# Score products by 64-row pairs and groups of four slots in a fused cross-attention, distance-attention and expert kernel

**Trace summary.** One profiled execution on the slowest core, in us unless ns is written; L12 is line 12 of the kernel. 1 busy time (PEld: TensorE's weight loads), 2 busy tenths in 40 slices (PEclk: granted clock), 3 DMA queues, 4 the chain that ended last, 5 costly groups with the idle time before them and its releaser, 6 DMA issues. The chain is left out here.

```text
span 1161.3 us, 33359 instructions
## 1 busy us (share of the span) xinstructions
PE 1071.6 (92%) x13853; PEld 785.4 (68%) x13853; DVE 806.5 (69%) x1178; ACT 898.3 (77%) x1608; POOL 691.5 (60%) x603
## 2 busy tenths in 40 slices
PE   5789999999999999999999999999999898766698
PEld 3467777777777777776767676767777787542355
DVE  5978686867677777767686868686867657565322
ACT  5788878787888888888888888888888786589543
POOL 5566666666666666666666666666776555346023
PEclk9999999999999999999999999999999999776689
DMA  9201010101010101010101010101040110000000
GB/s 328 58 19 38 20 39 20 38 20 38 21 38 20 39 20 38 20 39 20 38 20 39 20 38 20 39 20 38 20 138 20 25 50 26 2 1 1 1 1 19
DMA packets 32487, 42.00 MB, mean 36 GB/s; under 512 B 2874, under 2 KB 26962, under 8 KB 32338
## 3 DMA queue, kind: packets, MB, share of 16 engines
q1 hardware_dynamic: 32338, 39.88, 12.6%
HBM read 22.57 MB, written 0.52 MB: 20 GB/s over the span
## 5 line engine op out<-in xcount | busy, mean ns | idle before, releaser
L1860 POOL TENSOR_TENSOR psums<-probs 128x512 f16<-128x512 f32 x512 | 590.0, 1163 | 337.4 <-ACT probs L1536 177.4
L1536 ACT ACTIVATE probs<-ps 128x512 f32<-128x512 f32 x512 | 304.3, 598 | 55.3 <-PE ps L1361 54.6
L1674 DVE TENSOR_REDUCE m_part<-ps 128x2 f32<-128x1024 f32 x256 | 311.9, 1221 | 30.1 <-PE ps L1310 27.1
L1361 PE MATMUL ps<-q,k 128*128 128x256 f16 x1024 | 252.6, 274 | 0.0
L1359 PE MATMUL ps<-q,k 128*128 128x256 f16 x1024 | 252.6, 274 | 0.0
L1534 ACT ACTIVATE probs<-ps 128x512 f16<-128x512 f32 x384 | 228.6, 595 | 29.9 <-PE ps L1361 26.1
L1376 PE MATMUL ps<-v_sb,probs 128*128 128x65 f16 x2048 | 242.2, 194 | 10.2 <-issue 8.6
L1379 PE MATMUL ps<-v_sb,probs 128*128 128x64 f16 x2048 | 240.1, 192 | 0.0
L1381 PE MATMUL ps<-v_sb,psums 128*128 128x65 f16 x2048 | 239.2, 194 | 0.0
L1376 PEld LDWEIGHTS ps<-v_sb,probs 128*128 128x128 f16 x2048 | 189.3, 98 | 62.4 <-issue 41.6
L1664 DVE TENSOR_TENSOR k<-ps,k 64x512 f16<-64x512 f32 x256 | 176.2, 688 | 51.7 <-ACT k L1491 47.5
(11 more groups left out here) (235 smaller groups left out, 1624.1 us busy)
## 6 DMA issues: line engine op xcount, KB each, us to landing
k<-k SPq DMA_DIRECT2D x64, 256.0 KB, 3.7
ctx_hi<-in_L_ffn_W_dram SPq DMA_DIRECT2D x2, 2048.0 KB, 10.7
wqk_raw<-in_L_xattn_w_q_dram SPq DMA_DIRECT2D x16, 128.0 KB, 3.5
wqk_raw<-in_L_xattn_w_k_dram SPq DMA_DIRECT2D x16, 128.0 KB, 3.5
probs<-in_ctx_dram SPq DMA_DIRECT2D x4, 512.0 KB, 7.4
wv_raw<-in_L_xattn_w_v_dram SPq DMA_DIRECT2D x16, 128.0 KB, 3.4
k<-in_ctx_dram SPq DMA_DIRECT2D x4, 512.0 KB, 9.8
wo_raw<-in_L_xattn_w_o_dram SPq DMA_DIRECT2D x16, 128.0 KB, 3.1
```

The costliest lines, as they stand in the source:

```text
L1361: mm = pe.matmul(ps[:, SC + s % 2, cols], k2[:, par, h, keys], q2[:, par, h, :], start=False, stop=True)
L1536: nc.scalar.activation(p_raw[:, s % NX, :, :], scored, ACT.Exp, scale=XSCALE) \
L1674: nc.vector.tensor_reduce(m_part[:, j, t, :], ps[:, bank:bank + 2, :], AX.X, ALU.max) \
L1860: nc.gpsimd.tensor_tensor(p_lo[:, s % NP, :, :].rearrange("p h q -> p (h q)"), p_raw[:, s % NX, :, :].rearrange("p h q -> p (h q)"), p_hi[ ...
```

**Starting point.**

- time, median of 3 runs (lowest to highest): 1162.96 us (1162.23 to 1164.67)
- profiled execution: 1163.09 us, span 1161.3 us
- TensorE products busy: 1071.6 us (92%)
- TensorE weight loads busy: 785.4 us (68%)
- ScalarE busy: 898.3 us (77%)
- VectorE busy: 806.5 us (69%)
- GpSimd busy: 691.5 us (60%)
- DMA: 42.00 MB, of which q1 39.88 MB, 12.6% of 16 engines

**Reference program.**

```python
x = x + xattn(layernorm(x), ctx, ctx)      # 16 heads of 64
    # q = x @ w_q; k = ctx @ w_k; v = ctx @ w_v
    # softmax(q k^T / 8) v, then @ w_o
x = x + attn(layernorm(x))                 # 16 heads of 16
    # softmax(-arccosh(hyperbolic distance(q, k))) v, then @ wo.T
x = x + ffn(layernorm(x))                  # best of 8 experts per token
    # gelu(x @ W1[e] + b1[e]) @ W2[e] + b2[e]
```

**Change tried.** Keys and queries are stored with both heads one above the other, once as a high part and once as a low part. A score is then three 64-row products for each head (high with high, high with low, low with high), the two heads in the two row halves, into two banks, one a head; each bank holds two slots. The shift comes from one more 64-row product a head of 512 columns, with a constant tile and the rows of maxima. Steps but the last go by groups of four slots: a maxima unit, two pairs of slots, the second maxima unit, a chunk of values, a chunk of the next step's keys, and the weighted values of the group before. Exponentials are made once in fp32, over two slots of one head; their fp16 high part is then a copy from it (three of four by ScalarE, one by VectorE, where before ScalarE made a second exponential for three of four). The DMA copies of the keys and the constant rows beside them are gone. The last step goes by pairs of slots, and holds seven chunks of values instead of five. The buffers of the second and third block are placed anew, and some expert splits move later.

```diff
-SC = 0
+SCORE_BANKS = ((0, 1), (3, 4))
 ACC = 2
-PM = 3
+FREE = 3
 PK = 4
 PV = 5
 MX = 6
+SIDE = 7
 TURNED = 2
 EARLY = 2
-ROWS_AT = (6, 12, 18, 24)
-LATER_AT = {1: (2, 0), 2: (2, 1), 4: (3, 0), 6: (3, 1), 7: (4, 0), 9: (4, 1), 11: (5, 0), 13: (5, 1),
-            15: (6, 0), 17: (6, 1), 19: (7, 0), 20: (7, 1)}
-
-
-
-CHUNKS = (("k", 0), ("k", 1), ("v", 3), ("k", 2), ("k", 3), ("v", 4), ("k", 4), ("v", 5),
-          ("k", 5), ("v", 6), ("k", 6), ("k", 7), ("v", 7), ("v", 0), ("v", 1), ("v", 2))
-K_AT = {2 * p + 1: j for p, (what, j) in enumerate(CHUNKS) if what == "k"}
-V_AT = {2 * p + 1: j for p, (what, j) in enumerate(CHUNKS) if what == "v"}
-AHEAD = max(j for p, (what, j) in enumerate(CHUNKS) if what == "v" and p >= 13) + 1
-MAX_AT = {3: 0, 5: 1, 7: 2, 8: 3, 10: 4, 12: 5, 13: 6, 14: 7, 16: 8, 18: 9, 20: 10, 21: 11,
-          23: 12, 24: 13, 26: 14, 28: 15}
-Q_AT, OT_AT, Y_AT, M_AT = 0, 7, 12, 30
-LAG = 3
-OUT_AT, NORM_AT = LAG, LAG + 1
-ACT_HI = tuple(s for s in range(TK // P) if s % 4 != 1)
-DVE_HI = tuple(s for s in range(TK // P) if s not in ACT_HI)
-TURN_AT = {14: 0, 17: 1, 23: 2, 26: 3}
-XT_AT, VARIANCE_AT, ROOT_AT, NORMALISED_AT = 20, 13, 16, 17
+PERIODS = SLOTS // 4
+PAIRS_A_STEP = SLOTS // 2
+LATER_AT = {q: q + EARLY for q in range(KCH - EARLY)}
+OT_IN, Y_IN, SPLIT_V_IN, SPLIT_K_IN, Q_IN = 1, 2, 3, 4, 6
+TURN_IN = {3: 0, 4: 1, 5: 2, 6: 3}
+VARIANCE_IN, ROOT_IN, NORMALISED_IN, XT_IN = 3, 4, 5, 7
+OUT_AT, NORM_AT, OT_AT, Y_AT = 4, 5, 7, 12
+BY_ACT = (0, 2, 3)
...
-        k1 = sb("k1", [P, B, 2, TK], FP16)
-        k2 = sb("k2", [P, B, 2, TK], FP16)
-        q1 = sb("q1", [P, B, 2, TQ], FP16)
-        q2 = sb("q2", [P, B, 2, TQ], FP16)
+        k_p = sb("k_p", [P, B, 2, TK], FP16)
+        q_hi = sb("q_hi", [P, 3, TQ], FP16)
+        q_lo = sb("q_lo", [P, 3, TQ], FP16)
+        m_row = sb("m_row", [P, B, TQ], FP16)
+        level = sb("level", [P, P], FP16)
+        spare = sb("spare", [P, TK * 2])
...
             def maxima(u, n, par):
 
                 j, t = divmod(u, 2)
-                pe.wait_ge(s_kh, n * (2 * KCH) + 2 * (j + 1))
+                pe.wait_ge(s_kh, n * KCH + j + 1)
                 if u == 0:
                     pe.wait_ge(s_qh, n + 1)
-                if (n, u) == (0, 0):
-                    pe.wait_ge(s_ql, 1)
                 if n:
                     pe.wait_ge(s_red, n * NU + u)
                 else:
                     at_least(pe, s_red, u - 1)
-                bank = MX if n or t == 0 else SC
+                if (n, u) == (0, 0):
+                    pe.wait_ge(s_ql, 1)
+                if n and t == 0:
+                    pe.wait_ge(s_kl, n * KCH + j + 1)
+                if n == 1 and t == 0:
+                    at_least(pe, s_cl, min(2 * j - 1, NC * len(LATER_AT)))
+                if n == STEPS - 1 and t == 0 and j - 1 in TURN_IN:
+                    pe.wait_ge(s_ac, TURN_IN[j - 1] + 1)
+                bank = MX if n or t == 0 else SCORE_BANKS[0][0]
                 for h in range(2):
                     rows = slice(64 * h, 64 * h + 64)
-                    mm = pe.matmul(ps[:, bank + 1 - h, :], q1[rows, par, h, t * P:(t + 1) * P],
-                                   k1[rows, par, h, 512 * j:512 * (j + 1)], start=True, stop=True)
+                    mm = pe.matmul(ps[:, bank + 1 - h, :], q_hi[rows, n % 3, t * P:(t + 1) * P],
+                                   k_p[rows, par, 0, 512 * j:512 * (j + 1)], start=True, stop=True)
                 mm.then_inc(s_mx, 1)
 
...
-            def scores(g, s, n, par):
-
-                at_least(pe, s_exp, g - 1)
-                if s == 0:
-                    pe.wait_ge(s_mr, n + 1)
-                    pe.wait_ge(s_kl, n * KCH + KCH)
-                if (n, s) == (1, 0):
-                    pe.wait_ge(s_const, 9)
-                if s % (SLOTS // 2) == 0:
-                    pe.wait_ge(s_k2[2 * s // SLOTS], (n + 1) * 32)
-                keys = slice(s * P, (s + 1) * P)
-                for h in range(2):
-                    cols = slice(h * TQ, (h + 1) * TQ)
-                    pe.matmul(ps[:, SC + s % 2, cols], k1[:, par, h, keys], q1[:, par, h, :],
-                              start=True, stop=False)
-                    mm = pe.matmul(ps[:, SC + s % 2, cols], k2[:, par, h, keys], q2[:, par, h, :],
-                                   start=False, stop=True)
+            def shifts(n, pairs):
+
+                for pair in pairs:
+                    for h in range(2):
+                        rows = slice(64 * h, 64 * h + 64)
+                        pe.matmul(ps[:, score_bank(n, pair, h), :].rearrange("p (k q) -> p k q", k=2),
+                                  level[rows, :], m_row[rows, n % 2, :].unsqueeze(1).to_broadcast([64, 2, TQ]),
+                                  start=True, stop=False, skip_group_check=True)
+
+            def scores(n, pair, par):
+
+                for k in range(2):
+                    s = 2 * pair + k
+                    keys, cols = slice(s * P, (s + 1) * P), slice(k * TQ, (k + 1) * TQ)
+                    for i, (k_part, q_part) in enumerate(((0, q_hi), (0, q_lo), (1, q_hi))):
+                        for h in range(2):
+                            rows = slice(64 * h, 64 * h + 64)
+                            mm = pe.matmul(ps[:, score_bank(n, pair, h), cols], k_p[rows, par, k_part, keys],
+                                           q_part[rows, n % 3, :], start=False, stop=(i == 2),
+                                           skip_group_check=True)
                 mm.then_inc(s_sc, 1)
+
+            def scores_begin(n):
+                pe.wait_ge(s_mr, n + 1)
+                pe.wait_ge(s_kl, n * KCH + KCH)
+                pe.wait_ge(s_ql, n + 1)
+                if n == 0:
+                    pe.wait_ge(s_kl, KCH + 1)
+
...
+            def pv_before(n, q, slots):
+
+                for s in slots:
+                    g = (n * PERIODS + q - 1) * 4 + s
+                    if g >= 0:
+                        pv(g, g % SLOTS, g // SLOTS)
+
             def step(n):
-                par, b, more, first = n % 2, ORDER[n][1], more_after(n), n == 0
+                par, b, first = n % 2, ORDER[n][1], n == 0
+                for q in range(PERIODS):
+                    at_least(pe, s_exp, 4 * (n * PERIODS + q))
+                    if q == 0:
+                        scores_begin(n)
+                    maxima(2 * q, n + 1, 1 - par)
+                    shifts(n, (2 * q,))
+                    scores(n, 2 * q, par)
+                    shifts(n, (2 * q + 1,))
+                    scores(n, 2 * q + 1, par)
+                    maxima(2 * q + 1, n + 1, 1 - par)
+                    values_bank_free(n, q)
+                    project_v(q, n, par, b, PV)
+                    m, j = divmod((n + 1) * KCH + q + 1, KCH)
+                    if m < STEPS:
+                        pe.wait_ge(s_red, (n + 1) * NU + 2 * q + 2)
+                        project_k(j, m, m % 2, ORDER[m][1], MX)
+                    else:
+                        pe.wait_ge(s_red, (n + 1) * NU + 2 * q + 2)
+                        project_v(0, n + 1, 1 - par, ORDER[n + 1][1], MX)
+                    if first and q in LATER_AT:
+                        transposes_later(q, LATER_AT[q], 0)
+                    if n == DONE0 and q in TURN_IN:
+                        pe.wait_ge(s_red, (n + 1) * NU + 2 * q + 2)
+                        turn_weights(pe, TURN_IN[q])
+                    if q == PERIODS - 1:
+                        max_rows(n + 1)
+                    pv_before(n, q, (0, 1))
+                    if first and q in LATER_AT:
+                        transposes_later(q, LATER_AT[q], 1)
+                    if q == Y_IN and not first:
+                        project_o(n - 1, 1 - par)
+                    if q == Q_IN and n + 2 < STEPS:
+                        project_q(n + 2, par, ORDER[n + 2][1])
+                    if n == DONE0 and q == XT_IN:
+                        transposes_batch(pe, 0)
+                    pv_before(n, q, (2, 3))
+                    if q == OT_IN and not first:
+                        turn_output(n - 1)
+
...
+                for pair in range(PAIRS_A_STEP):
+                    pe.wait_ge(s_exp, 2 * (n * PAIRS_A_STEP + pair))
+                    if pair == 0:
+                        scores_begin(n)
+                    shifts(n, (pair,))
+                    scores(n, pair, par)
+                    beside(2 * pair)
+                    q, half = divmod(pair, 2)
+                    if q + 1 < KCH:
+                        if half == 0:
+                            values_bank_free(n, q + 1)
+                        project_v(q + 1, n, par, b, PV, (half,))
+                    pv_before(n, q, (2 * half, 2 * half + 1))
+                    beside(2 * pair + 1)
...
             def take_k(j, n, par, bank):
                 act.wait_ge(s_k, n * KCH + j + 1)
-                for h in range(2):
-                    rows = slice(64 * h, 64 * h + 64)
```

(205 more changed lines are left out.)

312 lines of the change are left out of this document (106 added, 206 removed).

**Outcome.** Change in run time: -3.0%.

The kernel after takes 1128.86 us (1126.64 to 1129.92, four runs) where the kernel before took 1162.93 us: a ratio of 0.9702 with a 95% interval of 0.9684 to 0.9721, 34 us. The profiled executions have spans of 1127.6 and 1161.3 us.

What follows compares the result with a forecast made beforehand. TensorE was taken to set the pace, losing time in switches between full-row and 64-row products; 120 groups times 0.21 gain 25 us, about 3 are lost, perhaps 2 come back: 1139 us, range 1115 to 1170.

Steps and rivals of the forecast that it cites:

- The main cause: Fifteen overlapping steps: switching between full-row and 64-row products loses about 0.42 us per four slots; one visit fewer saves 0.21.
- Alternating 64-row products with a weight load each: New scores on TensorE: 64-row pairs stream four slots as fast as before; the risk was that they don't overlap fully.
- The slower forecast: Incomplete overlap of 64-row products, or a ScalarE chain setting 7.1 us groups: 1193 us at 0.25 us a group; slower 0.15.
- The chain over the other engines: Per group: maxima and first scores 1.3, eight ScalarE operations, VectorE's key part 0.69, waits: 6.2 to 6.5 against TensorE's 6.6 us.
- the groups in which the chain might win: Groups that also split weights or turn outputs: there the chain over the other engines may outlast TensorE's period.
- the full-height copies: Keys' copies on ScalarE and VectorE: one operation instead of two halves (0.69 us each on VectorE); those engines aren't the limit.
- The length of a group: Four slots in the overlapping steps before the change: about 6.84 us, from 76 maxima products in 130 us.
- The sum: Whole kernel: 120 groups times 0.21 is 25 us gained, about 3 lost, perhaps 2 back from the first stage: about 1139 us.
- the first stage: The kernel's first stage: gives perhaps 2 us back.
- the last step and for extra waits: Last step, where each pair switches alone and expert splits move late, and extra waits: about 3 us lost.

**Why the prediction was right, and where its steps were off.**

**The main cause was named and is shown.** The prediction was 1139 us (1115 to 1170) on the ground that TensorE sets the pace and loses time whenever it goes from full-row products to 64-row products and back. The time is 1128.9 us, 34 below the kernel before, and the main cause is that the change halves the visits to 64-row products, from 16 to 8 a step. A visit alone cost 0.096 us on the way in and 0.104 on the way out, 0.200. In thirteen equal steps a step went from 57.01 to 55.05 us; 1.7 of these 1.96 us are bare changes (3.2 us a step before, 1.5 after), and 0.2 are waits around them (1.0 before, 0.8 after). Two kinds of run show that it is the change of row halves. In the kernel before, units of two full-row products one after the other, twice the streaming, made it only 0.8% slower (9 us, where the streaming alone would be over 50), and in the median both gaps were gone. In the kernel after, one value product moved in among the scores of each group, no work added, made it 27 us slower, and two made it 58 slower. Some three quarters of that is the changes, 0.20 us each; the rest is a longer wait for VectorE's reduction of the maxima, as the moved product no longer stands before the keys' products. The Trainium skill, "TensorEngine Tiling (Array Packing)", section "Tiling Modes", under "Key Properties", says that "Changing tiling mode (not just tile) drains the TensorE". By that rule the trace agrees: 0.1 us each way, and none between 64-row products of the two halves.

**Alternating 64-row products with a weight load each stream in full.** This was the way in which it could have become slower. Pairs of 256 columns start every 0.109 us, one pair for one full-row product, and the scores of four slots take 1.74 us as they did before. The slower forecast did not come.

**The chain over the other engines was rightly called close, but its path and length were off.** The prediction had it run over eight ScalarE operations and VectorE's key part and end at 6.2 to 6.5 us of a group in which TensorE works for 6.6, and it held that the copying engines aren't the limit. The traces show another path: the second maxima unit, VectorE's reduction of it, the six products of the next keys, ScalarE's copy of their high part, VectorE's low part, and the next maxima unit. The keys' first product starts 0.057 us after the reduction's end in all 80 groups read, about 0.04 us later than TensorE could, while ScalarE stands idle for 0.23 us before its copy of the keys in 60 of the 80. In four of the eight groups of a step, those in which TensorE has no output to turn or project, no queries and no rows of maxima to make, the chain wins: the unit waits about 0.115 us for the keys' low part, and the group takes 6.64 us, of which some 6.49 are TensorE's own. Two of these four also split weights and take as long as the other two, and the group that turns an output does not wait, so the prediction's guess of the groups in which the chain might win was off. When the keys' copies were again made in two halves, 1.30 us longer in the chain, all eight groups took 7.94 us and the kernel 1259 us, 127 more. So the full-height copies, told of as a relief on engines that don't limit, are needed for the new order to run near TensorE's pace. The kernel before bore the halves, perhaps because its keys went through two banks in turn, while now one bank serves maxima and keys; that was not tried. In the four groups where the chain wins, one change fewer at its ends would gain nothing by this reading; that was not tried either.

**The length of a group was misread.** The prediction took 6.84 us for four slots before, counted from 76 products in 130 us; the step says 57.01 / 8 = 7.13. The maxima units stand only at slots 3 to 28 of 0 to 31, so a short window catches them unevenly: 130 us of such steps hold 73 products on average. The error is 0.29 us, and the gain that was sought is 0.21.

**The sum came out too small, and its terms fit less well than its total.** It gave 25 us to 120 groups in fifteen steps, 2 to the first stage, and took off 3 for the last step and for extra waits: 24 gained. The profiled executions gained 33.4 in the fifteen steps, 5.4 before the first scores, and lost 5.1 from the last step's first scores on: 33.7. That thirteen of the steps gained 25.3, as much as the fifteen were to give, is chance. A step gained 1.96 us where 8 times 0.21 was forecast; the bare changes gave just that, 1.7, and the waits, of which a loss was forecast, fell too. The first and the fifteenth step gained 3.7 and 4.5 us; what they gained beyond 2.0 each was not taken apart. Before the first scores, TensorE's waits for VectorE's maxima fell from 6.9 to 2.1 us in the first 55 us; VectorE now does one key operation of 0.69 us for each 512 keys there instead of two, and three chunks of values are no longer made there, but one of keys is. The last step, with a change of its own for each pair and seven chunks instead of five, took 1.8 us longer for its scores, and what follows 3.3 longer: a loss was forecast rightly, and it is 5 us and not 3. Its parts were not taken apart.

**What to carry to other kernels.**

Count the changes between full-row and part-row products on TensorE before counting their columns: here each visit cost 0.20 us, nearly as much as the 512 columns that the pair of products saved, and putting all part-row work of a group together took 1.96 us from each step of 57. When an engine at 99% is regrouped, write down the chain that must close in one group, with every bank that is handed over in it: here each 0.1 us more in the copies comes out at TensorE in half of the groups, though the copying engines are idle for over a quarter of the time. For a change of 2% take the length of a step from one repeated instruction, not from counts in a window.

**What the hardware showed that was not expected.**

VectorE's cast of a slot's exponentials, 128 x 512 from fp32 to fp16 within the on-chip memory, took 0.43 us (median) before and 1.38 after, with the same shape and data. After, it starts just behind a GpSimd subtraction and ends shortly after that:

```profile
514.93 1.38 DVE L1739 CAST probs<-probs 128x512 f16<-128x512 f32 x1
```

```profile
514.87 1.16 POOL L1908 TENSOR_TENSOR psums<-probs 128x512 f16<-128x512 f32 x1 [1.53 <-ACT probs L1551]
```

Before, GpSimd was mostly idle when the cast ran:

```profile
504.88 0.42 DVE L1700 CAST probs<-probs 128x512 f16<-128x512 f32 x1
```

```profile
505.38 1.16 POOL L1860 TENSOR_TENSOR psums<-probs 128x512 f16<-128x512 f32 x1 [1.86 <-DVE probs L1700]
```

The two traces show that it is the overlap, as both hold casts of both kinds. In ten steps after, 10 of 80 casts run beside no GpSimd operation and take 0.42 us; before, 20 of 80 begin 0.91 us behind the start of one and take 0.53. All that overlap end 0.28 us after the GpSimd operation, whenever they began. The Trainium skill, "SBUF — State Buffer", section "SBUF: two separate sides", tells of a port pair that GpSimd and VectorE, in operations that use both of its ports, share as an exclusive lock, held for a whole instruction. By that rule the trace agrees in the main: 0.95 us more, though the cast ends 0.28 us and not 0.42 after the lock would be free. It ate what the full-height keys saved on VectorE (424 us busy in ten steps before, 427 after). TensorE's time does not show it, as VectorE's reductions still wait for the maxima units and its key operation for ScalarE's copy.

A copy on ScalarE from fp32 exponentials to fp16 took 632 ns where the second exponential from the score bank took 595 (both 128 x 512), so the copy itself is no gain.
